# Graph network kernel: row copies of SyncE in 16 pieces of 64 bytes, and every 44th chunk instead of every 58th

**Profiler page.** One profiled execution on the slowest core, in us unless ns is written; L12 is line 12 of the kernel. 1 busy time (PEld: TensorE's weight loads), 2 busy tenths in 40 slices (PEclk: granted clock), 3 DMA queues, 4 the chain that ended last, 5 costly groups with the idle time before them and its releaser, 6 DMA issues.

```text
span 4025.5 us, 58212 instructions
## 1 busy us (share of the span) xinstructions
PE 3056.8 (76%) x12631; PEld 2308.1 (57%) x12631; DVE 868.5 (22%) x1278; ACT 428.3 (11%) x1119; POOL 2917.3 (72%) x3092
## 2 busy tenths in 40 slices
PE   1776767777677777767768998899886778777777
PEld 1555555555455555555556676667664666665665
DVE  5221112112111121112112222222221222222221
ACT  3000000000000000000011111111111111111111
POOL 3777777777677777777767777777746777777775
PEclk6888888888788788888888999999987888988888
DMA  7433433433444343433334444444433443343442
GB/s 197 115 114 114 115 114 113 115 114 114 112 115 115 114 114 114 115 114 114 112 105 127 129 129 128 126 129 129 127 89 96 115 115 113 114 114 115 114 115 84
DMA packets 226544, 470.72 MB, mean 117 GB/s; under 512 B 65667, under 2 KB 127254, under 8 KB 226202
## 3 DMA queue, kind: packets, MB, share of 16 engines
q0 software_dynamic: 147648, 403.37, 35.1%
q10 hardware_dynamic: 50298, 41.55, 3.5%
q1 hardware_dynamic: 28256, 22.01, 2.1%
HBM read 428.29 MB, written 38.40 MB: 116 GB/s over the span
## 4 chain that ended last, share of the span: by engine, by line
POOL 70%; issue 23%; PE 4%; DMA 1%; ACT 1%; DVE 1%; ACTq 0%; POOLq 0%; SPq 0%; DVEq 0%
POOL ring L597 70%; PE ps L1035 2%; DMA ring<-h_dram,idx 1%; ACT Hs L655 0%; PE pB L343 0%; PE pD L367 0%; DMA onehot<-in_edge_type_dram 0%; PE pC L358 0%; PE pD L368 0%; DVE tT L765 0%; DMA h_dram<-Hs 0%; PE pA L336 0%; PE pB L344 0%; PE pB L376 0%; ACTq L623 0%
## 5 line engine op out<-in xcount | busy, mean ns | idle before, releaser
L1035 PE MATMUL ps<-ring,onehot 128*125 x7200 | 2091.8, 438 | 900.7 <-DMA ring<-h_dram,idx 621.2
L597 POOL DMA_INDIRECT ring<-h_dram,idx x2307 | 2185.9, 947 | 795.4 <-issue 758.8
L1035 PEld LDWEIGHTS ps<-ring,onehot 128*125 128x125 f32 x7200 | 1464.6, 216 | 1356.9 <-issue 1133.3
L597 POOL DMA_INDIRECT ring<-msg_dram,idx x769 | 728.8, 948 | 282.5 <-issue 234.1
L861 DVE SCALAR_TENSOR_TENSOR onehot<-dstf,bound,pI 128x2250 f32<-128x2250 f32 x200 | 511.5, 2558 | 41.8 <-issue 41.8
L399 ACT COPY tT<-pA 128x500 f32<-128x500 f32 (+1 forms) x200 | 104.7, 523 | 2489.8 <-PE pA L336 2488.9
L452 DVE TENSOR_SCALAR aggn<-ps,rdeg 125x256 f32<-125x256 f32 x150 | 72.5, 484 | 846.7 <-PE ps L1035 844.9
L458 DVE SCALAR_TENSOR_TENSOR Hs<-pB,Hs 125x256 f32<-125x256 f32 x100 | 42.4, 424 | 694.7 <-PE pB L344 694.7
L343 PE MATMUL pB<-wl,tT 128*125 128x256 f32 x600 | 183.0, 434 | 3.4 <-ACT tT L399 3.4
L343 PE MATMUL pB<-wr,tT 128*125 128x256 f32 x600 | 177.5, 424 | 0.0
L343 PEld LDWEIGHTS pB<-wl,tT 128*125 128x125 f32 x600 | 131.1, 219 | 30.0 <-issue 4.0
(11 more groups left out here) (131 smaller groups left out, 1230.1 us busy)
## 6 DMA issues: line engine op xcount, KB each, us to landing
ring<-h_dram SPq DMA_DIRECT2D x4992, 1.0 KB
ring<-h_dram,idx POOLq DMA_INDIRECT x2307, 2.8
ring<-msg_dram SPq DMA_DIRECT2D x1664, 1.0 KB
ring<-msg_dram,idx POOLq DMA_INDIRECT x769, 2.7
h_dram<-Hs ACTq DMA_DIRECT2D x100, 112.0 KB
msg_dram<-scr ACTq DMA_DIRECT2D x50, 224.0 KB
xt<-in_x_dram ACTq DMA_DIRECT2D x50, 125.0 KB
Hs<-in_x_dram SPq DMA_DIRECT2D x10, 560.0 KB
```

The costliest lines, as they stand in the source:

```text
L597: g.indirect_dma_start(ring[:, (c % R) * W:(c % R) * W + D], None, table, bass.IndirectOffsetOnAxis(idx[:, c:c + 1], 0))\
L1035: i = pe.matmul(ps[q][0:TN, 0:n], onehot[:, q, j, :], ring[:, bass.ds(offs[j], n)], start=(j == 0), stop=(j == J - 1))
```

**Timings so far.**

| | us |
|---|---|
| median of 3 runs | 4030.16 (4026.95 to 4032.33) |
| the profiled execution, its own time | 4027.65 |
| its span in the trace | 4025.5 |
| GpSimd (POOL) busy | 2917.3 (72%) |
| TensorE matmul (PE) busy | 3056.8 (76%) |
| chain that ended last, by engine | POOL 70%, issue 23%, PE 4% |
| DMA, mean over the span | 117 GB/s |

**Task.**

```python
h = relu(layernorm(x)); h[0] = mask_embed
deg = maximum(segment_sum(1, dst), 1)
for i in range(3):                                    # layers 0 to 2
    agg = segment_sum(h[src], dst) / deg              # gather 100000 rows of 1 KB, sum per node
    z = bn(agg @ Wl[i] + b[i] + h @ Wr[i])
    h = (relu(z) if i != 2 else z) + h
x = x + h; feat = relu(layernorm(x))
S = feat[src]                                         # layer 3
msgs = where(rel == r, edge_nn(S, W_rel[r], b_rel[r]))
agg = segment_sum(msgs, dst)                          # gather again, 100000 rows of 1 KB
x = x + mlp(lstm_like(agg))
```

**Patch.** SyncE's one-row copy of 1 KB (256 floats, contiguous on both sides) is written with a pattern of 16 runs of 64 bytes on both sides; the same bytes go to the same places. ROWS_EVERY goes from 58 to 44, so that SyncE fetches 17 chunks of a layer instead of 13, and GpSimd 765 instead of 769. The waits, slots and semaphore counts follow from the same formulas.

```diff
-ROWS_EVERY = 58
+ROWS_EVERY = 44
 ROW_CHUNKS = list(range(ROWS_EVERY - 1, CHUNKS, ROWS_EVERY))
...
                             for u in range(16):
-                                sp.dma_start(ring[p0 + u:p0 + u + 1, at:at + D], flat[:, bass.ds(rows[u], D)])\
+                                sp.dma_start(ring[p0 + u:p0 + u + 1, at:at + D].rearrange('a (k d) -> a k d', k=16), flat[:, bass.ds(rows[u], D)].rearrange('a (k d) -> a k d', k=16))\
                                     .then_inc(s_row[m % ROW_SEMS], 16)
```

**Outcome.** Change in run time: +9.8%.

The changed kernel takes 4425.53 us (median of 4 runs, 4422.95 to 4426.26) against 4030.53 us before (4 runs): a ratio of 1.098, 95% interval 1.0961 to 1.0999, some 395 us slower: the forecast direction, at about a third of the forecast size, within a range that was drawn wide.

What follows compares the result with a forecast made beforehand. SyncE was to bound: 1219 us of rows plus 46 us of TensorE tiles make 1265 a layer; four layers and a 63 us start give about 5120, stated as 5150 after end and store allowances; range 4000 to 5350 us.

Steps and rivals of the forecast that it cites:

- SyncE would become the bound: SyncE's queue: 17 chunks a layer at 0.56 us a row take 1219 us, more than GpSimd's 956.
- the cut would raise the cost of a row to 0.54 to 0.58 us: SyncE's row copies: 16 pieces hold the queue 287 to 328 ns instead of 220, 67 to 108 ns more a row.
- Its price from other copies: Cost of SyncE's cut copy, taken from many-row copies: 287 ns with 125 rows, 328 with 112.
- an even split might drop work: SyncE's copies: 16 equal parts save 87 ns, a row takes 0.385 us, SyncE keeps up, about 4010 us; chance 0.3.
- The case that the cut changes nothing: SyncE's issue cost stays as before; its 1028 us for 17 chunks still bind, near 4360 us; no separate chance.

**Why the direction was right and the size wrong.**

The forecast was 5150 us, 1120 us slower than before; measured were 395 us. The main cause of the 395 us: SyncE's time per row stayed at 0.478 us (before, with its waits for slots taken off, 0.477) and it got 17 x 128 = 2176 rows a layer instead of 1664, so that its queue, 1039 us a layer, overtook GpSimd's, 765 gathers at 1.25 us or 956 us. With the count of chunks changed alone, the kernel took 4426.06 us, and with the cut alone 4028.47 us, ratio 1.0005 to before.

- **That SyncE would become the bound: right.** Its queue has 72% of the chain that ended last, its waits for slots, 371.7 us before, are gone, and TensorE waits 1268.6 us for its rows. This held without the rise in cost that the forecast added: the higher number of rows was enough. With 96 instead of 128 rows in each of the 17 chunks the bound went back to GpSimd, and the kernel took 4002.43 us.
- **That the cut would raise the cost of a row to 0.54 to 0.58 us: wrong, and this is the step that failed.** The forecast took for granted that a pattern of 16 runs in the source is one in the instruction. Both sides are contiguous, so it was joined to one run: the copy stayed at 220 ns and at two packets a row, and a row at 0.478 us. This step put 5150 us in the place of 4425.
- **Its price from other copies: wrong as well.** The forecast took 287 to 328 ns from copies with 125 and 112 rows in ScalarE's queue. A copy in SyncE's queue in 16 runs that can't be joined measured 507 ns, and with it the kernel took 5285.59 us even at every 58th chunk. That the forecast of 5150 us lies near the time of this other kernel, with its 13 chunks a layer, is chance: at 0.755 us a row, 17 chunks would take 1642 us a layer.
- **That an even split might drop work (chance 0.3, 4010 us): wrong.** The real split raised the cost, from 220 to 507 ns a copy. It left 16 packets of 60 bytes and 16 of 4 bytes a row, where the joined copy leaves one of 1024 and one of 4. The Trainium skill, "DMA: Bandwidth & Descriptors", in the section on why a DMA increments its semaphore by 16 and not by 1, says that a copy uses the largest number of engines, 16 at most, that divides the size of the slowest dimension other than 1 on both sides, as the instruction carries it, and that each engine's last descriptor is a write to the semaphore. The packets agree, with 16 of 4 bytes for 16 runs that stay apart and one for the joined copy; which engines moved them no run here shows.
- **The case that the cut changes nothing (near 4360 us) was the one that came, and got no chance of its own.** Its sum is 65 us short, mainly by two terms: SyncE's rows took 4160 us in the four layers, 0.478 us each, where 4112 were counted at 0.472; and what follows SyncE's last copy of each layer, 52.6 us in the last one, took 199 us in all, where 184 were counted.
- **The size.** The forecast change of 1120 us is nearly three times the 395 us measured. The range, 4000 to 5350 us, was drawn over two outcomes, about 4010 and about 5150, and the measured 4425 us lies between them, where neither had put it.

**What to carry to other kernels.**

A rearranged pattern over contiguous memory is the same pattern: before costing a split, see whether it survives into the instruction, by its listed shape, or by the packets per copy in the DMA queues. When work is moved to a second queue, set its share by that queue's own time per item (here 0.478 us a row, with table loads, against 1.25 us per gather of 128 rows) and count how much of its waiting is left: in a layer, 93 us of waits for slots and 55 of those at the layer's end could be given up, and four more chunks needed 245. The 97 us in between, 389 in four layers, are nearly the 395 that the kernel lost.

**What was not expected of the hardware.**

Issuing one copy of a single row in 16 separate runs held SyncE's queue for 507 ns, longer than the median of a copy of 112 rows of 1 KB (328 ns) or of 13 (415 ns) of the output on ScalarE's queue, though it moves only 960 bytes. TensorE's mean granted clock fell from 0.860 to 0.811 and, with 16 runs a row, to 0.755, as its busy share fell from 76% to 64% and 52%, yet the mean matmul that sums gathered rows took 413 ns instead of 438 in the changed kernel: TensorE had more idle time, and the matmuls it ran were no slower, so the lower mean clock isn't where the 395 us went.
